# Weights of two feed-forward stages rounded one stage sooner, and an unrolled gate pre-pass, in a four-stage float32 kernel

### What is the reference?

```python
x = layernorm(x + attention(x, Wq, bq, Wk, bk, Wv, bv, Wo, bo))   # 16 heads of 16, causal, power-law decay
x = layernorm(x + fp4_ffn(x, w_gate, w_up, w_down))
x = layernorm(x + delta_rule(x, W_qkvz, W_ba, conv_w, dt_bias, A_log, norm_weight, W_out))  # 8 heads of 128, chunks of 64
x = layernorm(x + ternary_ffn(x, fast_b, w_fc, w_proj, u, v, gate))

def fp4_quant_dequant(x):            # blocks of 16; applied to inputs and weights of all three linears
    scale = max(max|x| of the block / 6, 1e-12)
    return GRID[searchsorted(MID, |x| / scale)] * sign(x) * scale
# fp4_ffn: h = silu(xq @ gq.T) * (xq @ uq.T); out = quant(h) @ dq.T

def _bitlinear(x, w):                # ternary weights
    scale = clip(mean(|w|, axis=1), 1e-05)
    return x @ (clip(round(w / scale), -1, 1) * scale).T
# ternary_ffn: h = _bitlinear(x, w_fc) + gate * (x @ v.T @ fast_b.T @ u.T); out = _bitlinear(relu(h)**2, w_proj)

# delta_rule, the gates: ba = x @ W_ba;  beta = sigmoid(b);  g = -exp(A_log) * softplus(a + dt_bias), summed within a chunk
```

### What does the change do?

One buffer, prep, is allocated for the whole program. During attention the three weight matrices of the first feed-forward stage are loaded into it, and 110 small steps on VectorE (11 pieces of at most 512 columns, ten steps each) round them: one step per slot in attention's last 14 units, the other 54 in its drain. In the delta rule w_fc and w_proj are loaded and made ternary there in 34 steps, two per pair from pair 5 on. In both feed-forward stages VectorE and ScalarE now share the copies of the transposed weights, over more banks. The gate block is unrolled and its three parts (transposes of X, projection with W_ba standing as the weights, transposes of the result) overlap over successive sequences, between them the steps that make the masks; the first pair's projection weights load in this block, and the row egl_row is loaded in the main block. In that block ScalarE's first copy of xT stands ahead of the decays.

```diff
+def ffn_weights(prep, I):
+
+    g, d = -(-I // P) * D, DC * I
+    return (prep[:, 0:g].rearrange("p (r k) -> p r k", k=D), prep[:, g:2 * g].rearrange("p (r k) -> p r k", k=D),
+            prep[:, 2 * g:2 * g + d].rearrange("p (r i) -> p r i", i=I), prep[:, 2 * g + d:])
...
+                def ffn_load(sp, i):
+
+                    if i < 2:
+                        raw, w = ((raw_g, w_gate), (raw_u, w_up))[i]
+                        sp.dma_start(raw[:, 0:KI - 1, :], w[0:(KI - 1) * P, :].rearrange("(r p) k -> p r k", p=P)).then_inc(raw_in, 16)
+                        sp.dma_start(raw[0:IR, KI - 1, :], w[(KI - 1) * P:I, :]).then_inc(raw_in, 16)
+                    else:
+                        sp.dma_start(raw_d[:, :, :], w_down.rearrange("(r p) k -> p r k", p=P)).then_inc(raw_in, 16)
+
...
+                    if k == 0 and u in (6, 8, 10):
+                        ffn_load(sp, (u - 6) // 2)
...
+                WSTEPS = 10
+                flat_g, flat_u, flat_d = flat(raw_g), flat(raw_u), flat(raw_d)
+                pieces = [(r[0:rows, c:c + cols], rows, cols) for r in (flat_g, flat_u)
+                          for c, cols, rows in ((0, 512, P), (512, 512, P), (1024, (KI - 1) * D - 1024, P), ((KI - 1) * D, D, IR))]
+                pieces += [(flat_d[:, c:min(c + 512, DC * I)], P, min(512, DC * I - c)) for c in range(0, DC * I, 512)]
+
+                def weight_step(n):
+
+                    x_, rows, cols = pieces[n // WSTEPS]
+                    j = n % WSTEPS
+                    nb = cols // FBLK
+                    v_, e_, g_ = (quant[0:rows, i * 512:i * 512 + cols] for i in range(3))
+                    amax_, sc_, rs_, rs2_ = (quant[0:rows, 1536 + i * 32:1536 + i * 32 + nb] for i in range(4))
+
+                    def by_block(ap):
+                        return ap.rearrange("p (n k) -> p n k", k=FBLK)
+
+                    def spread(ap):
+                        return ap.unsqueeze(2).broadcast_to([rows, nb, FBLK])
+
+                    if n == 0:
+                        dve.wait_ge(raw_in, 5 * 16)
+                    else:
+                        dve.wait_ge(wq_step, n)
+                    if j == 0:
+                        ins = nc.vector.tensor_reduce(amax_, by_block(x_), AX.X, ALU.max, apply_absolute_value=True)
+                    if j == 1:
+                        ins = nc.vector.tensor_scalar(sc_, amax_, 1.0 / 6.0, 1e-12, ALU.mult, ALU.max)
+                    if j == 2:
+                        ins = nc.vector.reciprocal(rs_, sc_)
+                    if j == 3:
+                        ins = nc.vector.tensor_scalar(rs2_, rs_, 1.0 - 2.0 ** -23, None, ALU.mult)
+                    if j == 4:
+                        ins = nc.vector.tensor_tensor(by_block(v_), by_block(x_), spread(rs2_), ALU.mult)
+                    if j == 5:
+                        ins = nc.vector.tensor_scalar(e_.bitcast(I32), v_.bitcast(I32), 0x7F800000, None, ALU.bitwise_and)
+                    if j == 6:
+                        ins = nc.vector.tensor_scalar(e_, e_, 1.0, None, ALU.max)
+                    if j == 7:
+                        ins = nc.vector.scalar_tensor_tensor(g_, e_, 1.5 * 2.0 ** 22, v_, ALU.mult, ALU.add)
+                    if j == 8:
+                        ins = nc.vector.scalar_tensor_tensor(x_, e_, -1.5 * 2.0 ** 22, g_, ALU.mult, ALU.add)
+                    if j == 9:
+                        ins = nc.vector.tensor_tensor(by_block(x_), by_block(x_), spread(sc_), ALU.mult)
+                    ins.then_inc(wq_step, 1)
+
+                WALL = len(pieces) * WSTEPS
+                EARLY = (UNITS - WUNIT) * TPS
+
+                def weight_span(u, k):
+
+                    if u < WUNIT:
+                        return 0, 0
+                    if u < UNITS:
+                        i = (u - WUNIT) * TPS + k
+                        return i, i + 1
+                    if u == UNITS:
+                        a_ = EARLY + min(k, 3) * 8
+                        return (a_, a_ + 8) if k < 3 else (a_, a_)
+                    if u == UNITS + 1 and k < 3:
+                        a_, n_ = EARLY + 24, WALL - EARLY - 24
+                        return a_ + n_ * k // 3, a_ + n_ * (k + 1) // 3
+                    return 0, 0
+
...
+                    for i in range(*weight_span(u, k)):
+                        weight_step(i)
...
-                for i in range(0, len(cuts), 4):
-                    act.wait_ge(wt_mm, i // 4 + 1)
-                    for j, (_, _, rows, cols, dst) in enumerate(cuts[i:i + 4]):
-                        done = nc.scalar.copy(dst, psG[(i // 4) % 2][0][0:cols, j * P:j * P + rows])
-                    done.then_inc(wt_out, 1)
+                for i in range(0, NCUT, 2):
+                    act.wait_ge(wt_mm, i + 1)
+                    for j, (_, rows, cols, dst) in enumerate(cuts[4 * i:4 * i + 4]):
+                        done = nc.scalar.copy(dst, psG[0][i // 2 % 3][0:cols, j * P:j * P + rows])
+                    done.then_inc(wt_out[0], 1)
...
+                for i in range(1, NCUT, 2):
+                    dve.wait_ge(wt_mm, i + 1)
+                    for j, (_, rows, cols, dst) in enumerate(cuts[4 * i:4 * i + 4]):
+                        done = nc.vector.tensor_copy(dst, psG[1][i // 2 % 3][0:cols, j * P:j * P + rows])
+                    done.then_inc(wt_out[1], 1)
...
-                ready = 0
-                for i in range(0, len(cuts), 4):
-                    need = max(j for j, *_ in cuts[i:i + 4]) + 1
-                    if need > ready:
-                        pe.wait_ge(wq_ready, need)
-                        ready = need
-                    if i >= 8:
-                        pe.wait_ge(wt_out, i // 4 - 1)
-                    for j, (_, src, rows, cols, _) in enumerate(cuts[i:i + 4]):
-                        done = nc.tensor.transpose(psG[(i // 4) % 2][0][0:cols, j * P:j * P + rows], src, ident[0:rows, 0:rows])
+                for i in range(NCUT):
+                    if i >= 6:
+                        pe.wait_ge(wt_out[i % 2], (i - 6) // 2 + 1)
+                    for j, (src, rows, cols, _) in enumerate(cuts[4 * i:4 * i + 4]):
+                        done = nc.tensor.transpose(psG[i % 2][i // 2 % 3][0:cols, j * P:j * P + rows], src, ident[0:rows, 0:rows])
                     done.then_inc(wt_mm, 1)
-                pe.wait_ge(wt_out, NCUT)
+                for i in range(2):
+                    pe.wait_ge(wt_out[i], (NCUT + 1 - i) // 2)
...
             with nc.Block() as block:
 
                 @block.sync
                 def _(sp):
-                    sp.dma_start(wba[:, :, :], W_ba.rearrange("(c p) n -> p c n", p=P)).then_inc(c_in, 16)
+                    sp.dma_start(wba[:, :, :], W_ba.rearrange("(c p) n -> p c n", p=P)).then_inc(wba_in, 16)
                     sp.dma_start(dtb_row[:, :], row_to_all(dt_bias)).then_inc(c_in, 16)
                     sp.dma_start(alog_row[:, :], row_to_all(A_log)).then_inc(c_in, 16)
+                    for e in E2:
+                        sp.dma_start(wh[e][:, :, :], Wq4[:, :, e * 4 * DK:(e + 1) * 4 * DK]).then_inc(w_in[e], 16)
                     sp.dma_start(nw_row[:, :], row_to_all(norm_weight)).then_inc(c_in, 16)
                     sp.dma_start(cw[:, :, :, :], conv_w.rearrange("(j h p) o k -> p j h (o k)", j=3, p=P)).then_inc(c_in, 16)
-                    sp.dma_start(wout[:, :, :], W_out.rearrange("(h p) n -> p h n", p=P)).then_inc(c_in, 16)
+                    sp.dma_start(wout[:, :, :], W_out.rearrange("(h p) n -> p h n", p=P)).then_inc(wout_in, 16)
                     sp.wait_ge(gdve, 1)
                     sp.dma_start(gates.rearrange("(a r) n -> r a n", r=P), gs[:, :, :]).then_inc(gates_out, 16)
                     sp.wait_ge(gact, 5)
                     sp.dma_start(glast.rearrange("(a r) n -> r a n", r=P), egl[:, :, :],
-                                 allow_slow_non_contiguous=True).then_inc(gates_out, 16)
-                    sp.wait_ge(gates_out, 32)
-                    sp.dma_start(egl_row[:, :], row_to_all(glast.rearrange("r n -> (r n)"))).then_inc(egl_in, 16)
-                    sp.wait_ge(egl_in, 16)
+                                 allow_slow_non_contiguous=True).then_inc(glast_out, 16)
+                    sp.wait_ge(gates_out, 16)
+                    sp.wait_ge(glast_out, 16)
 
...
-                    dve.wait_ge(c_in, 6 * 16)
-                    with dve.Fori(0, B) as b:
-                        dve.wait_ge(gxt_mm, b * DC + 2)
-                        nc.vector.tensor_copy(xT[:, 1, :], bk[0][1][:, :]).then_inc(gxt_out, 1)
-                        dve.wait_ge(ba_mm, b + 1)
-                        nc.vector.tensor_copy(ba[:, ds(b * TPS, TPS), :],
-                                              bk[0][2][:, 0:TPS * 2 * H].rearrange("p (t n) -> p t n", t=TPS)).then_inc(ba_out, 1)
+
+                    for b in range(B + 2):
+                        if b < B:
+                            dve.wait_ge(gxt_mm, b * DC + 2)
```

(156 more changed lines are left out.)

132 lines of the change are left out of this document (56 added, 76 removed).

### What does the profiler show before the change?

The page is one execution under the profiler, slowest core; times in us unless marked ns, Lnnn a source line. Parts: engine busy times, 40 slices in busy tenths (PEclk is TensorE's granted clock), DMA queues, the critical chain, the costliest instruction groups (busy, mean ns, idle before and its releaser), DMA issues. The chain is left out here.

```text
span 3402.8 us, 82116 instructions
## 1 busy us (share of the span) xinstructions
PE 3007.6 (88%) x33083; PEld 2098.0 (62%) x33083; DVE 2288.6 (67%) x5113; ACT 1231.2 (36%) x2979; POOL 1015.0 (30%) x1495
## 2 busy tenths in 40 slices
PE   6999999289976999999999999999999999997697
PEld 3444444156654767767777777777776776776465
DVE  4666667578853776677677677677677677675466
ACT  2434443133323333333334334334334334332354
POOL 2555555148841221221221221221221221221011
PEclk8999999599976999999999999999999999998799
DMA  2111111100001000000000001001001001000000
GB/s 79 34 32 34 31 34 27 36 1 1 1 14 36 21 23 24 20 23 24 20 18 29 20 17 30 21 17 30 20 18 30 21 17 30 21 14 2 26 25 26
DMA packets 94038, 80.40 MB, mean 24 GB/s; under 512 B 54992, under 2 KB 68320, under 8 KB 93664
## 3 DMA queue, kind: packets, MB, share of 16 engines
q1 hardware_dynamic: 93664, 75.18, 8.1%
HBM read 57.70 MB, written 4.85 MB: 18 GB/s over the span
## 5 line engine op out<-in xcount | busy, mean ns | idle before, releaser
L1649 PE MATMUL gd_bk<-gd_xT,gd_wh 128*128 128x512 f32 x768 | 397.3, 628 | 29.0 <-DVE gd_L L1471 13.5
L390 DVE TENSOR_REDUCE at_nm<-at_ring 128x2 f32<-128x256 f32 (+3 forms) x256 | 199.3, 821 | 148.1 <-PE at_ring L531 148.1
L1417 DVE SCALAR_TENSOR_TENSOR gd_YK<-gd_bk,gd_cw,gd_YK 128x511 f32<-128x511 f32 (+2 forms) x384 | 283.0, 743 | 17.3 <-ACT gd_YK L1290 11.6
L1475 DVE COPY_PREDICATED gd_U<-gd_mU,gd_bk 128x256 f32<-128x256 int32 x320 | 141.3, 441 | 217.6 <-PE gd_bk L1849 151.8
L1827 PE MATMUL gd_bk<-gd_L,gd_NT 64*64 64x64 f32 x5120 | 209.8, 224 | 67.5 <-DVE gd_L L1477 45.2
L1844 PE MATMUL gd_bk<-gd_U,gd_ZS 64*64 64x64 f32 x5120 | 213.0, 227 | 39.3 <-ACT gd_ZS L1383 39.2
L1372 ACT COPY gd_O<-gd_bk 64x128 f32<-64x128 f32 x448 | 108.4, 259 | 360.6 <-PE gd_bk L1785 359.7
L1827 PEld LDWEIGHTS gd_bk<-gd_L,gd_NT 64*64 64x64 f32 x5120 | 175.2, 136 | 100.8 <-DVE gd_L L1477 58.8
L1383 ACT COPY gd_ZS<-gd_bk 128x256 f32<-128x256 f32 x320 | 115.0, 369 | 330.8 <-PE gd_bk L1827 327.7
L1844 PEld LDWEIGHTS gd_bk<-gd_U,gd_ZS 64*64 64x64 f32 x5120 | 180.1, 140 | 85.2 <-ACT gd_ZS L1383 43.5
L276 POOL TENSOR_TENSOR at_PT<-at_PT,at_dm 128x1024 f32<-128x1024 f32 (+3 forms) x128 | 197.3, 1541 | 10.7
(11 more groups left out here) (358 smaller groups left out, 6930.7 us busy)
## 6 DMA issues: line engine op xcount, KB each, us to landing
gd_wh<-in_L_attn_W_qkvz SPq DMA_DIRECT2D x64, 512.0 KB, 3.7
gd_gb<-gates SPq DMA_DIRECT2D x128, 64.0 KB, 3.3
X<-in_L_attn_x SPq DMA_DIRECT2D x8, 512.0 KB, 8.5
at_QT<-at_QS SPq DMA_DIRECT2D x128, 32.0 KB, 2.0
at_KT<-at_KS SPq DMA_DIRECT2D x128, 32.0 KB, 2.0
at_OC<-at_Ob SPq DMA_DIRECT2D x128, 32.0 KB, 1.9
at_RC<-inverse SPq DMA_DIRECT2D x128, 32.0 KB, 1.8
out_x<-X SPq DMA_DIRECT2D x8, 512.0 KB, 2.9
```

The source lines that it names most:

```text
L390: nc.vector.tensor_reduce(nm[v % 2][:, k, c0:c0 + HS + 1:HS], set_of(s, 2 + p)[:, :, 0:n], AX.X, ALU.max).then_inc(max_done, 1)
L1417: nc.vector.scalar_tensor_tensor(out[:, s:W], bank_[:, 0:W - s], cw[:, j, head(f, e), CONVK - 1 - s:CONVK - s], out[:, s:W], ALU.mult, ALU ...
L1475: last = nc.vector.copy_predicated(U[e][:, :, :], wide(mU[l]), chunks(A_[e], 1))
L1649: ins = nc.tensor.matmul(out[:, :], wh[e][:, k, col * DK:(col + 1) * DK], xT[:, k, :], start=k == 0, stop=k == DC - 1)
```

### How fast was the old version?

| | us |
|---|---|
| median of three executions | 3402.85 |
| profiled execution, its own time | 3404.48 |
| its span | 3402.80 |
| TensorE (PE) busy | 3007.6 |
| VectorE (DVE) busy | 2288.6 |
| attention, last instruction of VectorE ends | 634.1 |
| first feed-forward, first instruction | 635.30 |
| delta rule, first DMA issue; gate loop on TensorE | 988.49; 998.83 to 1048.3 |
| ternary stage, first DMA issue | 3146.28 |

### What was expected?

The prediction took stage borders, where TensorE waits for VectorE and DMA, as the bound: 3402.85 - 100 (41 + 35 + 24 removed) + 18 (returned VectorE work) = 3321 us, range 3302 to 3345.

### Did it help?

Faster: a run takes 2.6% less time than it did.

Four executions after the change took 3312.68 to 3318.70 us, median **3315.18 us**; the kernel before, run on the same chip, took 3403.35 us in the median. The ratio is 0.9742, with a 95% interval of 0.9725 to 0.9759. The profiled span fell from 3402.8 to 3314.3 us, by 88.5 us.

A forecast was written before the change was run, and what follows sets the result against it.

The forecast's parts named there:

- First feed-forward: Border before the first projection: early loads and rounding let it start near 652 instead of 693.05, 41 us less.
- 11 us for the transposes with their copies: First feed-forward set-up: 36 transposes and their split copies remain, about 11 us, then the first tile's unchanged 6 us chain.
- Attention's slots: Attention's last 14 units: 56 added steps delay VectorE's add, for which TensorE waits; 10 us charged.
- its strongest risk: Attention's last 240 us: TensorE's clock falls to 1.2 GHz, adding over 100 us, ending near 3425; chance of slower 0.03.
- Attention's drain: End of attention: 54 steps fill waits such as the 11.59 us one and overflow by 4 us.
- 23 us for 56 steps: Attention's last 14 units: VectorE's 56 rounding steps take about 23 us, 0.4 us each.
- Delta rule: Set-up before its first projection: 24 us less from gate batches, 4 from the last DMA, 7 from weights and xT copy.
- The end of the pass: End of the delta rule's gate pass: last DMA leaves, 4 us; first projection no longer waits until 1075.39, 7 us more.
- the pace of the gate pass: Delta rule's gate block: about 4.2 us per batch instead of 6.17, starting near 989 instead of 998.8; 24 us less.
- Ternary stage: Set-up before its main loop, where TensorE waits 33.48 us for VectorE: 24 us less.
- its steps in the delta rule: Delta rule: ternary steps, 16 us of work placed between levels, cost 4 us.
- The wait that the forecast left in the set-up: Ternary set-up: only the small weights' DMA and their 2.3 us chain still hold the last copies.

### Why was the prediction right, and where its steps missed?

The kernel took 3315.2 us; 3321 was predicted, 3302 to 3345 as the range. **The main cause of the gain is that three stage borders lost serial work that TensorE waited for**: the time from a stage's end to the next one's first main matmul fell by 44.2 us ahead of the first feed-forward (58.96 to 14.79), by 42.0 ahead of the delta rule (87.73 to 45.76) and by 24.1 ahead of the ternary main loop (44.94 to 20.85), 110.3 us in all. The main cause of what is missing from that is VectorE's rounding steps in attention, which made attention 23.0 us longer.

**First feed-forward, 41 us predicted, 44.2 measured.** Right in mechanism and nearly in size. The forecast left 11 us for the transposes with their copies, ahead of the unchanged chain of the first tile; the 36 transposes took 6.96 us and their last copy ended 7.7 us after their start. That term, too large by 3 us, is the difference. With the weights loaded early but rounded at the stage's start the set-up took 49.71 us, so 9.3 us of the gain are the DMA wait and 34.9 the rounding. But most of the rounding's part comes back: that kernel took 3327.2 us against 3315.2, so moving the rounding earned 12 us net, not 35 (the intervals leave some 6 us to either side).

**Attention's slots, 10 us predicted, 11.8 measured; right in size, wrong in mechanism.** The forecast charged about 0.2 us to each of the last 56 slots. The traces show that most slots pay nothing: from unit 23 to unit 27, twenty steps, the kernel after keeps its distance of 7.0 us from the kernel before. It loses 3.3, 4.2 and 4.8 us at three places, in units 18, 22 and 30, where a rounding step and the layer norm's four statistics and four aggregates all stand in front of VectorE's add. TensorE waits 0.98, 2.03 and 3.81 us there for that add, where it waited 0.38, 0.39 and 1.05 us before. Behind the first two waits the granted clock stands at 0.50 and 0.57 (1.2 GHz for all or nearly all of it) for 6 and 7 us, where it is 1.00 in the kernel before. With the step moved out of just those slots the clock stayed at 1.00 between 380 and 590 us, attention's slots ended at 611.6 instead of 620.6 us (608.9 before the change), and the kernel took 3306.4 us. Of these 9.0 us it had gained 1.1 before the first rounding step, so 7.9 of the 11.8 us are these steps. The third place is explained only in part. The clock falls there in the kernel before too (0.68 from 600 to 605 us), and with the step moved (0.50 in the same stretch); moving the step gave back 1.7 of its 4.8 us. The Trainium skill, page "TensorE: Matmul & The Clock Gate", Part 1, says that the array's default is the 1.2 GHz level, that activity releases it to 2.4 GHz, and that this gate has only these two levels; the granted clocks here, 1.00 and 0.50 with mixtures only in stretches that hold a change, agree. The fall that the forecast named as its strongest risk (half clock over attention's last 240 us, 3425 us) did come, but for 6 to 7 us at a time, at two places in the middle of the slots.

**Attention's drain, 4 us predicted, 11.2 measured.** This is the sum's largest miss. The forecast set the 54 steps against the waits that stood in the drain, such as one of 11.59 us, and took them to fill these. But a wait in a chain of DMA, reciprocal, DMA, multiply and projection can be filled only up to the moment its answer comes. The first block of steps held the reciprocal back until 631.15, 10.5 us after the last weighted sum, against 5.4 before, and the second held the first residual add back for 3.7 us after its projection had ended. Without the 54 steps the drain took 27.3 us instead of 36.4 and the kernel 3305.1 us. Of the remaining 2.1 us, 1.8 are the second output projection, 3.78 us at half clock where it had been 2.00. Why the clock is low there is open: with the rounding put back into the feed-forward stage the slots ended at half clock for the most part too (0.67 from 590 to 600 us, 0.50 from 600 to 605), and the second projection took 1.99 us.

**Steps beside GpSimd.** The forecast took 23 us for 56 steps, 0.4 us each; they kept VectorE busy for 31.9 us. A 128x512 scalar_tensor_tensor of 0.69 us took 2.85 us when it began at 594.26, 0.06 us after GpSimd's 2.35 us multiply, and ended 0.56 us after that. The Trainium skill, page "SBUF — State Buffer", section "Who interferes with whom", says that a VectorE instruction with two inputs in SBUF contends with a GpSimd instruction that reads SBUF, and that the one that comes later waits; the trace agrees (2.85 against 0.69 us).

**Delta rule, 35 us predicted, 42.0 measured.** The end of the pass was right: 11 us predicted (4 for the last DMA, 7 for the copy of x and the weights), 10.8 measured. What was mis-sized is the pace of the gate pass: 4.2 us per sequence predicted, 3.19 at full clock measured. Counted from the stage's start, the last gate matmul ended 31.2 us earlier and not 24 (a start 9.8 us earlier and eight sequences 2 us shorter, the forecast's own terms, make nearer 26). Two errors met in that term. The two 512-column matmuls are four in the records, 1.89 us at clock 1.00 (four such records of the feed-forward's projection took 3.78 at 0.50), where 1.7 was taken; and beside it the transposes were taken at their half-clock time of 1.96. At half clock the new pass would have needed about 6.5 us per sequence (3.78, 1.95 for the transposes of x, 0.8 for the four small ones, an estimate from these rows), no better than the 6.17 before. By this estimate the gain from standing weights is the clock's: with the same overlapped order, but 16-column matmuls over loaded blocks of x, TensorE was busy 40.4 of 41 us at a granted clock of 0.50, a sequence took 5.02 us, and the kernel 3323.9 us. With no overlap and those matmuls it took 6.17 us per sequence and 3344.1 us. So of the 42.0 us, 13.2 are the start and the end, 17.2 the overlap with the masks in between, 11.6 the orientation of the matmul and the clock that came with it. The unrolling as such is worth nothing, since the serial pass written out keeps the hardware loop's 6.17 us.

**Ternary stage, 24 us predicted, 24.1 measured; its steps in the delta rule, 4 us predicted, nothing measured.** The wait that the forecast left in the set-up was there: VectorE waited 5.83 us for the small weights' DMA. Half of the 24 are the early rounding: with it put back, and the loads still early, the set-up took 32.9 us. The other half are the early loads together with the shared copies and a start of the transposes matrix by matrix, which no run separates. That kernel took 3321.0 us, only 5.8 more than 3315.2, although its set-up was 12.0 longer, since the rest of its stage ran 5.1 us faster: its clock stood at 1.00 in the stretch from 3118 us on, soon after its main loop had begun at 3114.7, where the changed kernel was still at 0.50 over 12 us after its own had begun at 3101.2. Why is open. The delta loop shows no cost of the steps: 2066.9 us with them, 2070.2 without, in a scatter of 2066.6 to 2070.3.

The sum, 100 us removed and 18 charged, was measured as 110.3 and 23.0. The drain's error of 7 us and the gate pass's error of 7 us cancel; what is left is mainly the 3 us more of the first feed-forward and the 4 us that the ternary steps did not cost, against 2 us more in attention's slots. That the total came within 6 us of the forecast is in part luck: two errors of 7 us with different causes happened to have opposite signs.

### What carries over to other kernels?

Moving an engine's set-up work into an earlier stage pays in full only where that engine idles and nobody waits for what it does next: here the ternary steps between the delta rule's levels cost nothing that shows, while the 4-bit rounding in attention gave back 21.6 of the 34.9 us that it took out of the next set-up, some 8 of them in three slots that already had layer-norm statistics in front of the add TensorE waits for. Place filler by what the engine's next result releases, not by its mean idle time, and beside a gain in a set-up look at the granted clock that the next stretch starts with. Where TensorE is busy at 0.50 with many narrow matmuls, try the narrow operand as the weights: the same product in wide ones brought the clock to 1.00.

### What was not expected of the hardware?

- **A busy TensorE may stay at half clock.** With 16 matmul records of 16 columns and 8 transposes per sequence it was busy 40.4 of 41 us at 0.50 throughout. With 4 records of 512 columns in their place (and 4 small transposes of the result) it went to 1.00 within 7 us, and eight 128x128 transposes fell from 1.95 to 1.09 us.
- **A short wait can cost more than itself.** Waits of 0.98 and 2.03 us, ahead of work that kept TensorE over 90% busy, were each followed by 6 to 7 us at or near half clock in the kernel after, and the two places cost 3.3 and 4.2 us. The five kernels with a rounding step ahead of these waits all show both falls, and the three without show neither. The kernel before waited for the same add too (7.6 us in all between 380 and 609 us, against 11.6 in the slots of the kernel after), and was busy for only 5.6 us of the stretch from 590 to 600 us, yet kept a clock of 1.00 up to 600 us. So neither the length of a wait nor the busy time alone tells whether the clock falls; what else must hold is open.
- **Elementwise steps on VectorE stretch beside GpSimd**: besides the 0.69 us step that took 2.85, a 128x512 tensor_scalar of 0.43 us took 1.73 (454.17, beside a GpSimd multiply that began at 453.26).
- **The same main loop can start at either clock.** From the ternary main loop's start to the end the same code took 208.0 us behind the longer set-up, where the clock was 1.00 from 3 us after its start on, 211.1 us in two kernels where it came 9 us in, and 213.1 us where it was still 0.50 at 12 us. What in the set-up decides this was not tried.
